# A decoder layer on one core: probabilities turned by TensorE into PSUM, turned tokens kept from the cross attention, choice kept token by token

### What is the reference?

```python
x = x + _L0_attn_ref(_layernorm(x), ...)                 # 16 heads, a bias by distance
x = x + _L0_xattn_ref(_layernorm(x), ctx_1024, ctx_1024, mask, ...)
x = x + _L0_ffn_ref(_layernorm(x), Wg, W1, W2)

def _L0_ffn_ref(x, Wg, W1, W2):                          # T = 8192 tokens, E = 8, F = 256
    cap = max(1, T // E)
    probs = jax.nn.softmax(x.reshape(T, D) @ Wg, axis=-1)
    pT = probs.T
    _, top_idx = jax.lax.top_k(pT, cap)                  # each expert takes its 1024 best tokens
    sel = jnp.zeros((E, T), dtype=bool).at[jnp.arange(E)[:, None], top_idx].set(True)
    masked = jnp.where(sel, pT, -jnp.inf)
    tok2exp = jnp.where(sel.any(axis=0), jnp.argmax(masked, axis=0), jnp.argmax(pT, axis=0))
    weights = jnp.take_along_axis(probs, tok2exp[:, None], axis=1)[:, 0]
    for e in range(E):
        h = jax.nn.gelu(xt @ W1[e], approximate=False) @ W2[e]
        out = out + jnp.where(tok2exp == e, weights, 0.0)[:, None] * h
```

### What was edited?

- `prx` is now a bank of PSUM. Four transposes by TensorE write it from every fourth column of `pr` (flattened by expert and tile), in place of eight transfers from SBUF to SBUF. The tokens come onto the partitions of an expert in another order, which the counts don't depend on.
- The turned, normalized tokens of the last three units (12 tiles) are written by the cross attention straight into `xtd`, which now lies in the space of `early`; `xd`, its 12 normalizations, their 12 transposes and 3 copies go.
- `hotb` is kept as token tile by expert instead of expert by tile; its readers turn their view, and the product with `within` goes to `taken`.
- W1 is counted on `w_loaded` and waited for at the first half product only; W2 is sent when W1 has landed. Some small preparations stand elsewhere, and the index copy is on GpSimd.

```diff
+        def xn2t_of(z):
+
+            kept_from = UNITS - DENSE // UT
+            return m.xtd[:, UT * P * (z - kept_from):UT * P * (z - kept_from) + UT * P] if known(z) and z >= kept_from else xn2t[:, :]
...
-                        last = nc.tensor.matmul(job[:, E * t:E * t + E], xn2t[:, P * t:P * t + P], m.wg[:, :], start=True, stop=True)
+                        last = nc.tensor.matmul(job[:, E * t:E * t + E], xn2t_of(z)[:, P * t:P * t + P], m.wg[:, :], start=True, stop=True)
...
-                    nc.scalar.activation(xn2t[:, :], pt[:, 0, :, :].rearrange("p g n -> p (g n)"), ACT.Copy).then_inc(xn2_copied, 1)
+                    nc.scalar.activation(xn2t_of(z), pt[:, 0, :, :].rearrange("p g n -> p (g n)"), ACT.Copy).then_inc(xn2_copied, 1)
...
-        prx = s.sb("prx", [P, COLUMNS])
+        prx = banks[1][:, 0:COLUMNS]
...
-        hotb = s.sb("hotb", [P, E, TILES], BF16)
+        hotb = s.sb("hotb", [P, TILES, E], BF16)
...
-        xd = s.sb("xd", [P, DENSE, D])
-        xtd = s.sb("xtd", [P, DENSE * P])
+        xtd = m.xtd
...
-        def move_probs(eng, experts):
-
-            for e in experts:
-                eng.dma_start(prx[16 * e:16 * e + 16, :], pr[:, e, :]).then_inc(probs_moved, 16)
...
-            sp.dma_start(w1[:, :, :], a["w1"]).then_inc(tables, 16)
-
-            sp.wait_ge(probs_done, 1)
-            move_probs(sp, range(0, E, 2))
+            sp.dma_start(w1[:, :, :], a["w1"]).then_inc(w_loaded, 16)
+
+            sp.wait_ge(w_loaded, 16)
             sp.dma_start(w2[:, :, :, :], a["w2"]).then_inc(w_loaded, 16)
-            sp.wait_ge(tables, 16 * 5)
+            sp.wait_ge(tables, 16 * 4)
...
-            pool.wait_ge(tables, 16 * 5)
-            pool.wait_ge(probs_moved, 16 * E)
-            pool.wait_ge(prepared, len(GROUPS) + 6)
+            pool.wait_ge(tables, 16 * 4)
+            nc.gpsimd.tensor_copy(m.rows[:, :, :, INDEX].rearrange("p u q -> p (u q)").bitcast(I32), index[:, :]).then_inc(rows_done, 1)
+            pool.wait_ge(prepared, 6)
             nc.gpsimd.tensor_copy(low[:, :], lowi[:, :]).then_inc(prepared, 1)
...
-            pe.wait_ge(tables, 16 * 5)
...
+                if i == 0:
+                    pe.wait_ge(w_loaded, 16)
...
-            for g, (first, size) in enumerate(GROUPS):
-                pe.wait_ge(prepared, g + 1)
-                for q in range(size):
-                    last = nc.tensor.transpose(tb[g][:, P * q:P * q + P], xd[:, first + q, :], m.ident[:, :])
-                last.then_inc(dense_made, 1)
-            pe.wait_ge(prepared, len(GROUPS) + 5)
-            pe.wait_ge(dense_taken, 1)
+            pe.wait_ge(probs_done, 1)
+            probs = pr[:, :, :].rearrange("p e t -> p (e t)")
+            for k in range(UT):
+                last = nc.tensor.transpose(prx[:, P * k:P * k + P], probs[:, k::UT], m.ident[:, :])
+            last.then_inc(probs_turned, 1)
+            pe.wait_ge(tables, 16 * 4)
+            pe.wait_ge(prepared, 5)
             for i in range(ROUNDS):
...
-            nc.tensor.matmul(ps_s[:, :, :], m.onesb[:, :], hotb[:, :, 0:SORTED], start=True, stop=True).then_inc(counted_hot, 1)
-            nc.tensor.matmul(ps_w[:, :, :], notbefore[:, :], hotb[:, :, 0:SORTED], start=True, stop=True).then_inc(counted_hot, 1)
+            chosen = hotb[:, 0:SORTED, :].rearrange("p t e -> p e t")
+            nc.tensor.matmul(ps_s[:, :, :], m.onesb[:, :], chosen, start=True, stop=True).then_inc(counted_hot, 1)
+            nc.tensor.matmul(ps_w[:, :, :], notbefore[:, :], chosen, start=True, stop=True).then_inc(counted_hot, 1)
...
-            act.wait_ge(probs_done, 1)
-            move_probs(act, range(1, E, 2))
-
-            act.wait_ge(tables, 16 * 5)
+            act.wait_ge(tables, 16 * 4)
             nc.scalar.activation(hita[:, -1:], levels[:, 0, 0:1], ACT.Gelu)
 
-            def copy_turned(g):
-                act.wait_ge(dense_made, g + 1)
-                nc.scalar.activation(xtd[:, tokens(g)], tb[g][:, 0:P * GROUPS[g][1]], ACT.Copy).then_inc(dense_taken, 1)
-
-            copy_turned(0)
...
-            for g in range(1, len(GROUPS)):
-                copy_turned(g)
...
+            for k, full in enumerate((0, COLUMNS // 4, COLUMNS // 2)):
+                nc.vector.memset(fullx[:, k:k + 1], float(full)).then_inc(prepared, 1)
+            nc.vector.tensor_tensor(notbefore[:, :], m.beforeb[:, :], m.onesb[:, :], ALU.subtract).then_inc(rows_done, 1)
...
-            for first, size in GROUPS:
-                for d in range(first, first + size):
-                    rows = row_of(d)
-                    last = nc.vector.tensor_scalar(xd[:, d, :], rows[:, 0:D], rows[:, MEAN:MEAN + 1], rows[:, RSTD:RSTD + 1],
-                                                   ALU.subtract, ALU.mult)
-                last.then_inc(prepared, 1)
-
-            dve.wait_ge(tables, 16 * 5)
-            then(nc.vector.tensor_tensor(notbefore[:, :], m.beforeb[:, :], m.onesb[:, :], ALU.subtract))
+            dve.wait_ge(tables, 16 * 4)
             nc.vector.tensor_copy(sameh[:, :], same[:, :]).then_inc(prepared, 1)
             nc.vector.tensor_scalar(halfh[:, :], same[:, :], -0.5, None, ALU.mult).then_inc(prepared, 1)
-            for k, full in enumerate((0, COLUMNS // 4, COLUMNS // 2)):
-                nc.vector.memset(fullx[:, k:k + 1], float(full)).then_inc(prepared, 1)
-            nc.vector.tensor_copy(m.rows[:, :, :, INDEX].rearrange("p u q -> p (u q)").bitcast(I32), index[:, :]).then_inc(rows_done, 1)
-            dve.wait_ge(probs_moved, 16 * E)
+            dve.wait_ge(probs_turned, 1)
...
-            nc.vector.scalar_tensor_tensor(out=hotb[:, :, :].rearrange("p e t -> p t e"), in0=taken[:, :, :], scalar=1.0,
+            nc.vector.scalar_tensor_tensor(out=hotb[:, :, :], in0=taken[:, :, :], scalar=1.0,
                                            in1=hit[:, :, :], op0=ALU.is_equal, op1=ALU.mult).then_inc(hot_ready, 1)
...
-            then(nc.vector.tensor_tensor(within[:, :, :], within[:, :, :], hotb[:, :, 0:SORTED], ALU.mult))
-            then(nc.vector.tensor_reduce(red[:, 0:SORTED], within[:, :, :].rearrange("p e t -> p t e"), AX.X, ALU.add))
+            then(nc.vector.tensor_tensor(taken[:, 0:SORTED, :], within[:, :, :].rearrange("p e t -> p t e"), hotb[:, 0:SORTED, :], ALU.mult))
+            then(nc.vector.tensor_reduce(red[:, 0:SORTED], taken[:, 0:SORTED, :], AX.X, ALU.add))
...
-            then(nc.vector.tensor_tensor(gates[:, :, :], hotb[:, :, SORTED:], best[:, SORTED:].unsqueeze(1).broadcast_to([P, E, DENSE]), ALU.mult))
+            then(nc.vector.tensor_tensor(gates[:, :, :], hotb[:, SORTED:, :].rearrange("p t e -> p e t"), best[:, SORTED:].unsqueeze(1).broadcast_to([P, E, DENSE]), ALU.mult))
...
+        m.early = m.sb("early", [P, EARLY + 1, UT * P])
+        m.xtd = m.early[:, 0:DENSE // UT, :].rearrange("p i n -> p (i n)")
...
-        m.early = m.sb("early", [P, EARLY + 1, UT * P])
```

More of the change, by code:

```diff
@@ L1053, in routing_and_experts @@
         exp_ready, counts_ready, counted, step = (s.sem(n) for n in ("exp_ready", "counts_ready", "counted", "step"))
-        shifted_logits, probs_moved, thr_back, hot_ready, counted_hot = (
-            s.sem(n) for n in ("shifted_logits", "probs_moved", "thr_back", "hot_ready", "counted_hot"))
+        shifted_logits, probs_turned, thr_back, hot_ready, counted_hot = (
+            s.sem(n) for n in ("shifted_logits", "probs_turned", "thr_back", "hot_ready", "counted_hot"))
         probs_done, thr_done, rows_done, slots_done, scattered = (
@@ L1111, in routing_and_experts @@
         gates = s.sb("dense_gates", [P, E, DENSE])
-        tb = [banks[i][:, :] for i in (4, 6, 7, 2)]
         hb = [banks[i][:, :] for i in (4, 5)]
@@ L1166, in h_taken @@
         def h_taken(n):
-            return 1 + 2 * n + 2 if n < IN_SEARCH else len(GROUPS) + IN_SEARCH + n + 1
+            return 2 * n + 2 if n < IN_SEARCH else IN_SEARCH + n + 1
         def added(n):
@@ L1235, in _ @@
             pool.wait_ge(slots_done, 1)
-            pool.wait_ge(rows_done, 2)
+            pool.wait_ge(rows_done, 3)
             pool.wait_ge(m.filled, 16)
@@ L1280, in second_product @@
                 if n == 0:
-                    pe.wait_ge(w_loaded, 16)
+                    pe.wait_ge(w_loaded, 32)
                 pe.wait_ge(dense_taken, h_taken(2 * n + 1))
@@ L1374, in _ @@
                     n, half = (i - 1) // 2, slice(2 * P * ((i - 1) % 2), 2 * P * ((i - 1) % 2) + 2 * P)
-                    act.wait_ge(dense_made, len(GROUPS) + i)
+                    act.wait_ge(dense_made, i)
                     nc.scalar.activation(hd[:, n // 2, n % 2, half], hb[(i - 1) % 2][:, 0:2 * P], ACT.Gelu).then_inc(dense_taken, 1)
-            for g in range(1, len(GROUPS)):
-                copy_turned(g)
             for n in range(IN_SEARCH, 2 * E * len(GROUPS)):
-                act.wait_ge(dense_made, len(GROUPS) + IN_SEARCH + n + 1)
+                act.wait_ge(dense_made, IN_SEARCH + n + 1)
```

(2 more changed lines are left out.)

### Where does the old version spend its time?

The page is one execution under the profiler, slowest core; times in us unless marked ns, Lnnn a source line. Parts: engine busy times, 40 slices in busy tenths (PEclk is TensorE's granted clock), DMA queues, the critical chain, the costliest instruction groups (busy, mean ns, idle before and its releaser), DMA issues. The chain is left out here.

```text
span 981.2 us, 21558 instructions
## 1 busy us (share of the span) xinstructions
PE 876.3 (89%) x7105; PEld 651.4 (66%) x7105; DVE 703.2 (72%) x1603; ACT 504.5 (51%) x962; POOL 392.1 (40%) x656
## 2 busy tenths in 40 slices
PE   4999999999999977699999999999973679998992
PEld 2667767776777655477777777777752335796992
DVE  4788878888787754588888888887853785355772
ACT  3665556555565434465666666666631754303550
POOL 5231122211230044456555554444232205774774
PEclk9999999999999988699999999999995569998997
DMA  4800000000000046200000100000002001117110
GB/s 127 188 12 23 11 11 11 21 11 11 11 0 1 1 95 100 54 23 12 23 22 21 39 25 21 21 11 1 1 1 65 38 0 34 64 67 200 50 50 21
DMA packets 45128, 36.77 MB, mean 37 GB/s; under 512 B 6390, under 2 KB 38523, under 8 KB 44816
## 3 DMA queue, kind: packets, MB, share of 16 engines
q1 hardware_dynamic: 40656, 28.85, 11.8%
q0 software_dynamic: 3552, 6.93, 2.1%
q10 hardware_dynamic: 864, 0.26, 0.2%
HBM read 19.88 MB, written 12.15 MB: 33 GB/s over the span
## 5 line engine op out<-in xcount | busy, mean ns | idle before, releaser
L931 DVE TENSOR_REDUCE self_mx<-self_sc 128x16 f32<-128x1024 f32 x64 | 78.4, 1225 | 31.2 <-PE self_sc L514 30.7
L822 ACT ACTIVATE cross_pts<-cross_pt 128x512 f32<-128x512 f32 x128 | 69.1, 590 | 48.9 <-PE cross_pt L529 48.8
L383 POOL TENSOR_SCALAR kx<-self_kt,gmask,bkg 128x512 f32<-128x512 f32 x32 | 24.3, 768 | 173.3 <-ACT self_kt L774 173.3
L822 ACT ACTIVATE self_pts<-self_pt 128x512 f32<-128x512 f32 x128 | 68.9, 590 | 42.8 <-PE self_pt L529 42.4
L931 DVE TENSOR_REDUCE cross_mx<-cross_sc 128x16 f32<-128x1024 f32 x64 | 78.4, 1225 | 12.4 <-PE cross_sc L514 8.5
L938 DVE TENSOR_TENSOR self_sh<-self_sc,self_mx 128x1024 f32<-128x1024 f32 x64 | 78.4, 1225 | 6.9
L938 DVE TENSOR_TENSOR cross_sh<-cross_sc,cross_mx 128x1024 f32<-128x1024 f32 x64 | 78.2, 1222 | 4.7
L529 PEld LDWEIGHTS cross_pt<-consts,cross_sh 128*128 128x128 f32 x512 | 58.4, 143 | 23.1 <-issue 23.0
L759 ACT ACTIVATE qx<-cross_job,bqs 32x512 f32<-32x512 f32 x62 | 42.1, 679 | 59.1 <-PE cross_job L589 57.9
L529 PE MATMUL cross_pt<-consts,cross_sh 128*128 128x128 f32 x512 | 68.3, 277 | 4.4 <-DVE cross_c L959 3.1
L1247 POOL DMA_INDIRECT out_dram<-orow,hd x59 | 58.0, 984 | 28.9 <-DVE orow L1548 16.7
(11 more groups left out here) (283 smaller groups left out, 2054.8 us busy)
## 6 DMA issues: line engine op xcount, KB each, us to landing
self_xin<-x_tiles_dram SPq DMA_DIRECT2D x16, 256.0 KB, 2.8
cross_xin<-x_rows_dram SPq DMA_DIRECT2D x16, 256.0 KB, 2.9
ctxt<-ctx SPq DMA_DIRECT2D x62, 64.0 KB, 2.4
sorted_rows<-pad SPq DMA_DIRECT2D x1, 3894.0 KB, 20.2
hd<-sorted_rows SPq DMA_DIRECT2D x3, 990.0 KB, 11.3
cross_ct<-ctx_turned_dram SPq DMA_DIRECT2D x11, 256.0 KB, 2.6
w<-w_dram SPq DMA_DIRECT2D x2, 1024.0 KB, 5.7
early<-ctx_turned_dram SPq DMA_DIRECT2D x5, 256.0 KB, 7.8
```

The costliest lines, as they stand in the source:

```text
L383: nc.gpsimd.tensor_scalar(m.kx[:, fu, :, g, :], keys_of(f).rearrange("p (b k) -> p b k", b=UB), m.gmask[:, g:g + 1], m.bkg[:, n_att, g:g + ...
L822: nc.scalar.activation(pts[:, c % 2, jj, :, :], pt[:, jj, :, :], ACT.Exp).then_inc(exp_ready, 1)
L931: nc.vector.tensor_reduce(mx[:, c % 2, :], scores_of(c), AX.X, ALU.max).then_inc(max_ready, 1)
```

### How fast was the old version?

| | before |
|---|---|
| median of 3 runs (lowest to highest) | 985.07 us (983.58 to 987.49) |
| the profiled execution: its time / its span | 982.97 us / 981.2 us |
| busy: PE, DVE, ACT, POOL | 876.3, 703.2, 504.5, 392.1 us |
| mean granted TensorE clock | 0.941 |
| 751.0 to 762.2, softmax to first count: PE, DVE, ACT busy | 2.69, 8.46, 2.90 us |
| 762.2 to 793.0, search: PE, DVE, ACT busy | 18.96, 22.76, 23.50 us |
| 793.0 to 817.0, choice and slots: PE, DVE, ACT busy | 17.78, 21.61, 8.81 us |
| 817.0 to 884.7, scatter and dense tiles: PE, DVE, POOL busy | 65.68, 28.42, 50.08 us |

### What was expected?

Router, search and choice were taken as one chain, mostly on VectorE, delaying the 52 scatters on GpSimd and so the end. Savings of 3.4 + 1.7 = 5.1 us gave 980.0 us, range 977.6 to 983.0.

### Did it help?

Faster: a run takes 0.54% less time than it did.

The changed kernel takes 979.34 us (median of 4 runs, 978.08 to 980.29) against 985.96 us for the kernel before (4 runs, 983.58 to 987.49): a ratio of 0.9946, 95% interval 0.9923 to 0.9969. A second set, on one chip, gave 978.70 us (10 runs) against 984.55 us (30 runs), 0.9949 (0.9930 to 0.9969). The kernel is faster, by just over half a per cent. The profiled execution gained less, 4.1 us: 982.97 us before, 978.86 after, spans 981.2 and 977.1 us.

The account below looks back on a forecast made before the run.

Parts of the forecast that it names:

- the way of the probabilities to the search: From ready probabilities to the first count: four transposes and PSUM masks replace eight transfers, 3.1 us for 6.5, saving 3.4 us.
- the choice: Writing the choice before the scatters: in order of tokens 0.69 to 0.76 us instead of 2.44, saving 1.7 us.
- the handovers: Between probabilities, transposes and masks: two handovers, priced at 0.2 us together.
- "Nothing" for the normalizations, transposes and copies: Before the search: the normalizations, their transposes and copies that go were hidden under the transfers, so removing them gains nothing.
- under 0.1 us for strided reads of the count products: At the products that count the choice: strided reads should cost under 0.1 us.
- The product and the reduction: Before the slots: turning the product costs about what its reduction saves.
- The scatters only move earlier as a block: The 52 scatters on GpSimd, after the choice: they only move earlier as a block.
- little room: Dense experts ended 0.85 us before the load of the sorted rows; they should move along but leave little room.
- The strongest way to the other side: Dense chain: TensorE stays at lower clock, eight pairs 1.70 us each, 6 us late, about 985.5 us; chance of slower 0.04.

### Why was the prediction right?

The forecast was 980.0 us, 977.6 to 983.0, by a sum of 5.1 us: 3.4 for the way of the probabilities to the search, 1.7 for the choice. Measured were 979.34 us at first and 978.70 us in ten more runs (the time was met because errors cancelled, see the end of this part). The main cause is the first term. Four transposes into PSUM replace eight transfers whose landing VectorE waited for, and the first count starts 2.84 us after the handover of the probabilities instead of 6.48. With the transfers alone put back the kernel took 982.34 instead of 978.70 us, 3.6 of the 5.9 us.

- **The way to the search, 3.4 us.** Measured 3.61 in the pair of traces, by the terms as priced: four transposes 1.13 us (I gave 1.0), masks out of PSUM 0.69 and 0.68 us (0.69), conversion 0.43. (With 0.2 for the handovers my terms add up to 3.0 us, not to the 3.1 that I took off.) One condition I did not price: VectorE no longer waits for W1, which landed at 759.0 us, 2.1 us after the transposes had ended. Out of SBUF a mask took 0.43 us. The trace agrees here with the Trainium skill, "VectorE: DVE Perf Modes", "Why PSUM operands drop a tier", by which a PSUM operand drops VectorE a mode, for fp32 to the slowest (the masks read the fp32 values as int32). Paying 0.25 us for each of two masks was little against the landing.
- **"Nothing" for the normalizations, transposes and copies: wrong for this kernel, though the sum stood.** They were hidden under the transfers, and with the transfers gone they no longer are. With only this work put back, the first count came 1.96 us later and the kernel took 981.20 instead of 978.70 us. The sum was right because it described the kernel with both parts; but over half of the 3.6 us at the first count is had only because the kept tokens (those that the cross attention has already normalized and turned) clear VectorE. Without the transposes, the kept tokens and the later W1 wait move the first count by 0.3 us.
- **The choice, 1.7 us.** Writing it went from 2.44 to 0.69 us, 1.75 less. The term beside it, under 0.1 us for strided reads of the count products, is one that was mis-sized: each went from 0.35 to 0.89 us at the full clock, and one of them lies on the way to the slots, so the term nets 1.2 us. The product and the reduction cancelled (0.39 up, 0.37 down), as said. On strides the Trainium skill, "SBUF — State Buffer", in its section on Door 1, says that SBUF is read in lines of 16 bytes, that two hits in a line are needed for full bandwidth, and that a stride of up to 8 bf16 costs nothing. Here the stride is just 8 bf16, every element opens a new line, and the trace has 0.54 us more for 416 columns: it fits the first two and not the last.
- **"The scatters only move earlier as a block".** They did, by 4.76 us, and the load of the sorted rows by 4.67. The dense chain (the 12 leftover tiles through all 8 experts) moved 4.2 us, and its last output was issued 0.38 us before the load instead of 0.83. That uses up the "little room": the load now follows directly behind that issue in the queue, so dense chain and scatters arrive together, and by this trace a gain for the scatters alone would no longer bring the load forward. The count products that the strided read made slower stand ahead of the dense chain on TensorE. But the prediction stopped at the load, and the end moved only 4.10. Between them the last loop fills. Of the 0.46 us lost there, 0.20 are lost before VectorE starts on the first sorted rows (2.50 us after the load instead of 2.30). The rest is lost while TensorE's granted clock is 0.50; 8 to 10 us after the load it is 0.82 in the changed kernel and 1.00 before. With the choice stored by expert the load came 1.16 us later counted from the handover, but the first output scatter only 0.28, and that kernel took 978.32 us, no more than the changed one. So the choice by token bought time at the load and next to none at the end. That the clock's return is the main reason is argued from the order of nine traces (below); no run changed the clock alone.
- **The strongest way to the other side, a lower clock for longer in the dense chain.** Its first step came, its price did not. Before, the twelve transposes of the normalized tokens kept TensorE busy until 762.3 us, and the clock was full from 763 to 766.3 us; in the changed kernel it stays at half, and the first dense product of the search takes 1.20 instead of 0.68 us. But that product is not on the way of the search: from the first count to the choice it takes 46.8 us in both. Behind the search the clock is full from 803.9 us before and from 800.0 us after; there it moved with the work.
- **What the sum missed in the other direction.** The traces account for 4.1 us, the medians for 5.9. In 23 of 51 timings of the kernel before the time is above 984.5 us, in none of 14 of the changed kernel above 980.3. (The bound is set by eye: the times run on without a clear gap, since the attention stages vary by 2.3 us themselves.) Two such executions were profiled: the last of the eight small transfers lands 5.9 and 6.4 us after its issue instead of 3.6, and the search starts 2.9 and 3.3 us later. The change removes those transfers and with them that risk. The 15 of 30 timings up to 984.5 us have a median of 982.3 us, as the kernel with the transfers put back has (982.34); so late transfers raise the median of all 30, 984.55 us, by about 2.2 us, an estimate from these two medians. With W2's load (1 MB, issued right behind them) held back until they had landed, 12 timings of the kernel before stayed within 984.5 us, where 5 of 17 beside them did not. That points to W2 as what delayed them, and does not prove it: the median gained only 0.8 us, and its interval reaches no gain at all. It fits the Trainium skill, "DMA: Bandwidth & Descriptors", "Queues, rings and completion order": an engine takes turns between the queues that have work, a packet at a time, and a later transfer may complete earlier. No run here shows the turns themselves.

So the forecast time was met closely because its errors cancelled. The sum of 5.1 us was 1 us too large for the execution that it was read from (0.5 us for the count products, 0.5 us for the filling of the last loop), and it left out the late transfers. By the timings the two parts are 3.6 us (982.3 to 978.7) for what the sum was about and 2.2 us for the late transfers. The sum was taken off the median of three runs, 985.07 us, two of them above 984.5 us; taken off the execution whose trace it was read from, 982.97 us, it would have given 977.9. That the base most likely held late transfers and the change removes them was luck.

### What carries over to other kernels?

Work that is hidden under a wait is free only as long as the wait is there: when a change takes the wait away, price what was under it, or move it too, as here the kept tokens and the wait for W1. A wait for several small transfers is a wait for the slowest of them, and a large load issued beside them may make it vary; read its spread over executions, not its median in one trace. A layout that makes a write cheap can make a read dear: follow every reader, and follow the gain to the engine that paces the end before counting it.

### What did the runs show of the hardware?

- A write of 512 bf16 values on VectorE with a stride of 64 elements took 2.44 us, in order 0.69 us; float32 reads in turned order cost 0.35 to 0.4 us more for 416 to 512 columns. A float32 write of 512 values with a stride of 64 elements (`pr`) took 1.02 us, in order 0.69: that is 0.33 us for the stride, where the bf16 write paid 1.75.
- A bf16 product over 416 columns read with a stride of 16 bytes took 0.89 us, in order 0.35 us. Four float32 transposes whose columns were also 16 bytes apart took 1.13 us, much as four contiguous ones (1.09 us at the same granted clock of 0.50): no penalty to be seen there.
- After the dense tiles TensorE stands idle for 4.5 to 4.9 us; its granted clock falls from 1.00 to 0.50 and is back at 1.00 only 7.2 to 9.0 us after the load. From VectorE's start on the first sorted rows to the first output scatter it took 7.20 to 7.55 us in the six traces where it came back within 8 us (kernel before three times and with W2 held back, choice by expert, normalizations put back) and 7.81 to 7.98 us in the three where it came back later (changed kernel twice, transfers put back), so when it comes back is worth up to 0.8 us here.
- VectorE started on the first sorted rows 2.25 to 2.30 us after the load's issue in the five traces where the last dense output was issued 0.8 us or more ahead of it, and 2.38 to 2.50 us in the four where it stood directly ahead (0.38 us).
